# A graph-attention and expert layer on one core: planning the edge steps and projecting the nodes as one stage

## The chip, the cores and the metric

The kernel runs on one core of a Trainium2 chip. The metric is the device time of one execution in microseconds (us); of several runs the median counts.

## The reference

`x` holds 3125 nodes of 256 features, and 50,000 edges `src -> dst` come sorted by `dst`. The first half is a graph-attention layer on the layer-normed nodes:

```python
xn = (x - mean(x)) / sqrt(var(x) + 1e-5)                  # per node
Q, K, V = xn @ Wq + bq, xn @ Wk + bk, xn @ Wv + bv        # 8 heads of 32
s = (Q * K).sum(-1) / sqrt(32)                            # per node and head
alpha = leaky_relu(s[src] + s[dst], 0.2)                  # edges and self loops
a = softmax of alpha over the edges of each dst
attn = segment_sum(V[src] * a, dst)
h = batch_norm(xn + attn @ Wo + bo); h = batch_norm(h + relu(h @ W1 + b1) @ W2 + b2)
x = x + h
```

The second half sends each node to two of six experts of three layers each and adds the weighted result to `x`.

## The kernel before

Nodes lie in NT = 25 tiles of 128 rows (the last holds 53). Edges lie in 391 tiles of 128; an edge tile is worked on once for each node tile ("window") that its destinations touch, which gives STEPS = 416 steps in 26 batches of 16. The stages run one after the other, each in a block of its own that ends with all engines meeting: `plan_steps`, `project_nodes`, `run_steps`, `merge_attention`, `feed_forward`, `route_nodes`, `run_experts`. Each engine (PE is TensorE, DVE VectorE, ACT ScalarE, POOL GpSimd, SP SyncE, which issues most transfers) takes its instructions in the order in which they are written, and waits on semaphores; nothing reorders them.

`plan_steps` (line 264 on) finds which edge tile and which window each step has. SP first loads the edge indices, then all of `x` (`xN`, in the memory of `edges_x_rows`), then the weights `wqkv` and the `bias`. ACT issues eight small loads (`prevI`, `nextI`: the last and first destination of neighbouring edge tiles) and then clears `home`, the sums of attention, 7072 columns, with one copy of a zero. POOL writes number ramps (`iota`) and the identity matrix `ident`. DVE clears buffers, turns the ramps into constants, waits for the 14 index loads (`idx_in`), converts the indices, and computes for every step whether a tile has started (`started`). PE counts these with a product of ones (`psCount`, `counted`). From the count DVE makes the tile of each step and a 0/1 matrix `sel`. PE then picks, with four products against `sel`, four per-step tables (`psSel`: destinations, sources, neighbours, next destinations), which ACT and DVE copy out. In the same stage DVE takes the mean and variance of all 25 node tiles (`bn_stats`, `bn_aggr`), and ACT their root.

`project_nodes` (line 124 on) goes over the 25 tiles. ACT normalizes a tile (`xn`), PE transposes it (two 128x128 parts), ACT copies the transpose out of PSUM (`xnT_ring`, "evacuate"), POOL keeps a copy (`all_xnT`), PE multiplies it with `wqkv` (four products: 512 and 256 columns, two halves of depth, fp32), DVE adds the bias, multiplies queries with keys and sums per head ("heads", three instructions), SP stores the row block in `node_table`, ACT keeps the scores `s` (`keep_s`). The buffers `psT`, `psQKV`, `qkv`, `xnT_ring` are double: the product of tile j waits for heads of tile j-2, heads of tile j for the store and `keep_s` of tile j-2. The tiles run in loops of pairs.

`run_steps` follows: POOL gathers each step's 128 rows of `node_table` by the picked sources, one gather for each of the 416 steps, and DVE adds each step's sums into `home`.

Of the kernel before, what the change touches and what calls it, by code (L numbers as in the profile page):

```python
# [23 lines left out]
P = 128  # L24
N = 3125
D = 256
# [97 lines left out]
def project_nodes(nc, a, io, keep, nodes):  # L124

    xnT, sTab, ident = keep["xnT"], keep["sTab"], keep["ident"]
    xN, wqkv, bias, meanvar, rstd = (nodes[n] for n in ("xN", "wqkv", "bias", "meanvar", "rstd"))
    xn = a.sb("xn", [P, 2, D])
# [3 lines left out]
    offset = a.sb("offset", [P, NT])  # L132
    psT = [a.ps(f"psT{i}", [P, 512]) for i in range(2)]
    psQKV = [a.ps(f"psQKV{i}", [P, 1024]) for i in range(2)]

    chain = a.sem("dve_chain")
    xn_ready = a.sem("xn_ready")
    xnT_done = a.sem("xnT_transposed")
    xnT_ready = a.sem("xnT_ready")
    xnT_kept = a.sem("xnT_kept")  # L140
    offset_ready = a.sem("offset_ready")
    s_kept = a.sem("s_kept")
    act_passed = a.sem("act_passed")
    go = a.sem("pool_passed")
    qkv_done = a.sem("qkv_product")
    row_ready = a.sem("row_ready")
    row_out = [a.sem(f"row_out{i}") for i in range(2)]

    block = a.ctx.enter_context(nc.Block())

    @block.sync
    def _(sp):
        def store_row(j, k):
            sp.wait_ge(row_ready, j + 1)
            sp.dma_start(io["table"][bass.ds(j * P, P), :], qkv[:, k, 2 * D:]).then_inc(row_out[k], 16)

        in_pairs(sp, NT, store_row)
        sp.wait_ge(row_out[0], 16 * ((NT + 1) // 2))
        sp.wait_ge(row_out[1], 16 * (NT // 2))

    @block.gpsimd
    def _(pool):
        def keep_xnT(j, k):
            pool.wait_ge(xnT_ready, j + 1)
            apart(pool, go)
            nc.gpsimd.tensor_copy(xnT[:, :, bass.ds(j * P, P)],  # L166
                                  xnT_ring[:, k, :].rearrange("p (c n) -> p c n", c=DC)).then_inc(xnT_kept, 1)

        in_pairs(pool, NT, keep_xnT)

    @block.scalar
    def _(act):
        def normalize(j, k):
            if not isinstance(j, int) or j >= 2:
                act.wait_ge(xnT_done, j - 1)
                apart(act, act_passed)
            row = bass.ds(j, 1)
            nc.scalar.activation(xn[:, k, :], xN[:, row, :].rearrange("p a d -> p (a d)"), ACT.Identity,
                                 bias=offset[:, row], scale=rstd[:, row]).then_inc(xn_ready, 1)

        def evacuate(j, k):
            act.wait_ge(xnT_done, j + 1)
            if not isinstance(j, int) or j >= 2:
                act.wait_ge(xnT_kept, j - 1)
                act.wait_ge(qkv_done, j - 1)
            nc.scalar.copy(xnT_ring[:, k, :], psT[k][:, 0:D]).then_inc(xnT_ready, 1)  # L186

        def keep_s(j, k):
            act.wait_ge(row_ready, j + 1)
            apart(act, act_passed)  # L190
            nc.scalar.copy(sTab[:, bass.ds(j, 1), :].rearrange("p a h -> p (a h)"), qkv[:, k, 3 * D:]).then_inc(s_kept, 1)


        def step(j, k):
            evacuate(j, k)
            normalize(j + 2, k)
            keep_s(j - 2, k)
        act.wait_ge(offset_ready, 1)
        normalize(0, 0)
        normalize(1, 1)  # L200
        for j in range(2):
            evacuate(j, j)
            normalize(j + 2, j)
        with act.Fori(1, (NT - 3) // 2) as i:
# [1814 lines left out]
```

## Time and profile before

| | us |
|---|---|
| median of three runs (1087.52 to 1091.35) | 1090.78 |
| the profiled execution's own time | 1094.14 |
| its span in the trace | 1092.4 |

The profiled execution is 3.4 us above the median. Between its time and its span lie 1.74 us that the trace doesn't show. The profile is read in three views: busy time of each engine in stretches of the span; the instructions in order of time (start, duration, engine, line, what is written and read, how many are merged into the row, and in brackets the idle time before them with what ended it); and groups of like instructions with their mean duration.

### The profile page before, as it was taken

To read this page: it belongs to the slowest core of one execution; us is meant where nothing else is said; L and a number is where in the kernel's file an instruction comes from. 1 tells how busy PE (TensorE), PEld (TensorE's weight loads), DVE (VectorE), ACT (ScalarE), POOL (GpSimd) and SP (SyncE) were. 2 spreads that over 40 slices of the span, in tenths; PEclk is the share of its full clock that TensorE was granted. 3 is DMA by queue.
4 is the path that set the end of the run, shared out by engine and by line. 5 is a ranking of instruction groups with operands and counts; after the bars stand their busy time and mean duration, and the time that the engine had idled before them with its cause. 6 is when DMAs were issued, how large, how long until landed. Compare 5 with 4: busy or idle time off the path is not lost. (4 is left out here: it accounts for less than half of the span.)

```text
span 1092.4 us, 14804 instructions
## 1 busy us (share of the span) xinstructions
PE 810.8 (74%) x3650; PEld 520.1 (48%) x3650; DVE 690.3 (63%) x1805; ACT 513.3 (47%) x1267; POOL 541.9 (50%) x580
## 2 busy tenths in 40 slices
PE   3999357677777787776786783879986429999970
PEld 1555235444444554443443441434445328888850
DVE  6466558778787788787787887952238562222227
ACT  3332766566575665665665630212226324444430
POOL 0111677777777777777777721300000025777640
PEclk9999558889999788899899888889998759999995
DMA  5011663444344334334344310063002112223229
GB/s 175 20 50 50 170 203 106 109 110 108 107 110 110 107 108 110 106 109 108 107 110 108 108 44 0 1 210 110 0 1 77 44 29 66 95 92 98 87 63 348
DMA packets 61769, 105.78 MB, mean 97 GB/s; under 512 B 16361, under 2 KB 43006, under 8 KB 61694
## 3 DMA queue, kind: packets, MB, share of 16 engines
q0 software_dynamic: 25152, 70.42, 23.0%
q1 hardware_dynamic: 35674, 34.49, 9.6%
q8 instruction: 31, 0.51, 0.2%
q14 instruction: 44, 0.36, 0.1%
q10 hardware_dynamic: 868, 0.00, 0.0%
HBM read 87.94 MB, written 16.93 MB: 96 GB/s over the span
## 5 line engine op out<-in xcount | busy, mean ns | idle before, releaser
L589 POOL DMA_INDIRECT steps_rows<-node_table,plan_step_srcI x416 | 398.3, 957 | 135.4 <-issue 125.4
L972 PE MATMUL steps_psHome<-steps_rows,steps_hotHome 128*128 128x272 f32 x832 | 309.6, 486 | 63.1 <-DVE edges_home L758 32.4
L758 DVE TENSOR_TENSOR edges_home<-edges_home,steps_psHome 128x272 f32 x416 | 180.0, 433 | 97.4 <-PE steps_psHome L972 69.8
L972 PEld LDWEIGHTS steps_psHome<-steps_rows,steps_hotHome 128*128 128x128 f32 x832 | 155.5, 220 | 147.8 <-DVE edges_home L758 80.3
L633 ACT ACTIVATE steps_away<-plan_iota,plan_negRel 128x128 bf16<-128x128 f32 x416 | 132.0, 390 | 0.0
L837 DVE TENSOR_TENSOR steps_rows<-steps_rows,steps_psExp 128x1024 f32<-128x1024 f32 x104 | 126.2, 1214 | 0.3 <-ACT steps_psExp L660 0.3
L1803 POOL DMA_INDIRECT experts_xg<-x_rows,dense_gatherI x54 | 61.2, 1133 | 94.6 <-POOLq L1990 78.4
L668 ACT CAST steps_hotHome<-steps_hot 128x512 f32<-128x512 bf16 x104 | 64.2, 617 | 69.0 <-PE steps_psHome L972 69.0
L1809 POOL DMA_INDIRECT expert_rows<-experts_zo,dense_scatterI x54 | 53.5, 992 | 37.8 <-DVE experts_zo L1868 30.5
L252 PE MATMUL project_psQKV<-nodes_wqkv,project_xnT_ring 128*128 128x512 f32 (+1 forms) x200 | 69.9, 494 | 0.0
L636 ACT ACTIVATE steps_hot<-steps_away 128x512 bf16<-128x512 bf16 x104 | 65.5, 630 | 3.3
L654 ACT COPY steps_hotT<-steps_psHot 128x512 bf16<-128x512 bf16 x104 | 55.7, 586 | 18.8 <-PE steps_psHot L929 18.8
L1860 DVE COPY experts_wbuf<-dense_ew 128x1028 f32 x30 | 21.4, 717 | 64.3 <-ACT experts_h L1841 63.6
L1868 DVE TENSOR_TENSOR experts_zo<-experts_psE,dense_eb 128x256 f32<-128x256 f32 x54 | 22.8, 424 | 59.9 <-PE experts_psE L1926 59.9
L922 PE MATMUL steps_psJoin<-all_ident,steps_ss 128*128 128x128 f32 x26 | 9.6, 368 | 65.4 <-ACT steps_ss L644 65.4
L1841 ACT ACTIVATE experts_h<-experts_psB,experts_wbuf 128x256 f32<-128x256 f32 (+1 forms) x60 | 27.2, 453 | 65.3 <-PE experts_psB L1915 65.2
L166 POOL COPY all_xnT<-project_xnT_ring 128x256 f32 (+1 forms) x25 | 10.3, 414 | 90.5 <-ACT project_xnT_ring L186 90.5
L1915 PE MATMUL experts_psA<-experts_xgT,experts_wbuf 128*128 128x256 f32 (+1 forms) x240 | 53.6, 367 | 0.8 <-ACT experts_xgT L1829 0.8
L1926 PE MATMUL experts_psE<-dense_ew,experts_h 128*128 x216 | 52.1, 382 | 1.3 <-ACT experts_h L1841 0.5
L1915 PE MATMUL experts_psB<-experts_h,experts_wbuf 128*128 128x256 f32 (+1 forms) x240 | 52.5, 362 | 0.0
L1241 ACT ACTIVATE ffn_hidden<-ffn_psF,all_b 128x512 f32<-128x512 f32 (+1 forms) x28 | 17.7, 633 | 71.8 <-PE ffn_psF L1253 71.4
L1253 PE MATMUL ffn_psF<-all_xnT,all_w 128*128 (+2 forms) x112 | 47.1, 576 | 5.5 <-DVE all_xnT L1281 5.5
(330 smaller groups left out, 1268.8 us busy)
## 6 DMA issues: line engine op xcount, KB each, us to landing
steps_rows<-node_table,plan_step_srcI POOLq DMA_INDIRECT x416, 2.8
experts_z<-expert_rows SPq DMA_DIRECT2D x12, 512.0 KB, 8.1
node_table<-project_qkv SPq DMA_DIRECT2D x25, 132.0 KB, 1.7
edges_x_rows<-node_table SPq DMA_DIRECT2D x1, 3200.0 KB
edges_x_rows<-in_x_dram SPq DMA_DIRECT2D x1, 3072.0 KB
dense_xN<-in_x_dram SPq DMA_DIRECT2D x1, 3072.0 KB
dense_ew<-in_L_ffn_expert_w_dram SPq DMA_DIRECT2D x4, 768.0 KB
x_rows<-route_x SPq DMA_DIRECT2D x6, 512.0 KB, 2.9
```

The source lines that it names most:

```text
L252: last = nc.tensor.matmul(psQKV[k][:, lo:hi], xnT_ring[:, k, c * P:(c + 1) * P], wqkv[:, c, lo:hi], start=(c == 0), stop=(c == DC - 1))
L589: pool.indirect_dma_start(rows[b % RING][:, s, 0:ROW], None, io["table"], bass.IndirectOffsetOnAxis(plan["srcI"][:, b * SB + s:b * SB + s ...
L633: last = nc.scalar.activation(away[:, g % 2, s, :], plan["iota"][:], ACT.Abs, bias=plan["negRel"][:, bass.ds(x * SB + g * G + s, 1)])
L636: nc.scalar.activation(hot16[:, k, g, :, :], away[:, g % 2, :, :], ACT.Relu, bias=1.0, scale=-1.0).then_inc(hot_ready, 1)
L654: nc.scalar.copy(hotT[:, g % 2, :, :], psHot[g % 2][:]).then_inc(hotT_ready, 1)
L668: nc.scalar.copy(hotHome[:, g % 2, :, :], hot16[:, k, g, :, :]).then_inc(home_hot_ready, 1)
L758: nc.vector.tensor_tensor(h, h, psHome[(k * SB + s) % BANKS][:, 0:HOME], ALU.add).then_inc(home_added, 1)
L837: nc.vector.tensor_tensor(v, v, ex, ALU.mult).then_inc(msg_ready, 1)
L972: nc.tensor.matmul(psHome[(k * SB + s) % BANKS][:, 0:HOME], hotHome[:, s // G % 2, s % G, :], rows[k][:, s, :], start=True, stop=True).the ...
L1803: pool.indirect_dma_start(xg[:, i % GRING, b, :], None, io["x2"], bass.IndirectOffsetOnAxis(gatherI[:, col:col + 1], 0)).then_inc(gathered ...
L1809: pool.indirect_dma_start(io["mixed"], bass.IndirectOffsetOnAxis(scatterI[:, col:col + 1], 0), zo[:, i % 2, b, :], None).then_inc(zo_out[i ...
L1915: last = nc.tensor.matmul(ps[o][:, 0:slots], wbuf[:, i % 2, lo:lo + P], src[:, i % 2, c, 0:slots], start=(c == 0), stop=(c == DC - 1))
```

## The change

The two stages become one block, `plan_and_project`. `x` is loaded and its statistics are taken in four groups of tiles, 0 to 3, 4 to 11, 12 to 17, 18 to 24 (`XGROUPS`). The projection starts with the first group; the plan's work and the statistics of the later groups stand between its tiles, at tile numbers written out by hand. The loops of ACT, DVE and PE over the tiles are unrolled. `home` is cleared by a POOL memset instead of the ACT copy, before POOL's first copy of a transpose. The plan's products use two PSUM buffers (`psPick`) instead of five.

SP and POOL, whole:

```diff
     def _(sp):
+        sp.dma_start(xN[:, 0:4, :], x_tiles(0, 4)).then_inc(x_in[0], 16)
+        for n, w in enumerate(("Wq", "Wk", "Wv")):
+            sp.dma_start(wqkv[:, :, n * D:(n + 1) * D], ...).then_inc(w_in, 16)
+        sp.dma_start(xN[:, 4:12, :], x_tiles(4, 12)).then_inc(x_in[1], 16)
         sp.wait_ge(pads, 4)
         for name, t in (("src", srcI), ("dst", dstI)):
             ...
+        for n, b in enumerate(("bq", "bk", "bv")):
+            sp.dma_start(bias[:, n * D:(n + 1) * D], io[b].partition_broadcast(P)).then_inc(bias_in, 16)
+        sp.dma_start(xN[:, 12:18, :], x_tiles(12, 18)).then_inc(x_in[2], 16)
         sp.wait_ge(x_pad, 1)
         ...
-        sp.dma_start(xN[:, 0:NT - 1, :], ...).then_inc(x_in, 16)
-        ...
+        sp.dma_start(xN[:, 18:NT - 1, :], x_tiles(18, NT - 1)).then_inc(x_in[3], 16)
+        in_pairs(sp, NT, store_row)
     def _(pool):
-        nc.gpsimd.memset(zero[:], 0.0).then_inc(zero_ready, 1)
         nc.gpsimd.iota(tileI[:], ...).then_inc(iotas, 1)
         ...
         nc.gpsimd.affine_select(out=ident[:], ...).then_inc(ident_ready, 1)
+        nc.gpsimd.memset(home[:], 0.0)
+        in_pairs(pool, NT, keep_xnT)
```

ACT, DVE and PE, the order between the tiles:

```diff
     def _(act):
-        nc.scalar.copy(flat, bcast(zero[:, 0:1], [P, (NT + 1) * HOME]))
+        std(0)
+        normalize(0)
+        normalize(1)
+        for j in range(NT):
+            evacuate(j)
+            if j == 0:
+                std(1)
+            if j == 8:
+                std(2)
+            if j == 14:
+                std(3)
+            if j + 2 < NT:
+                normalize(j + 2)
+            if j >= 2:
+                keep_s(j - 2)
+            if j == 13:
+                act.wait_ge(picked, 1)
+                nc.scalar.copy(dst[:], psPick[0][:, 0:STEPS]).then_inc(dst_kept, 1)
...
     def _(dve):
...
+        dve.wait_ge(x_in[0], 16)
+        stats(0, 4)
+        variance(0)
+        offsets(0)
+        dve.wait_ge(x_in[1], 16)
+        stats(4, 12)
+        variance(1)
+        offsets(1)
+        dve.wait_ge(bias_in, 48)
+        for j in range(NT):
+            heads(j)
+            if j == 1:
+                convert_indices()
+            if j == 2:
+                keys()
+            if j == 3:
+                starts_of((0, 1))
+            if j == 4:
+                starts_of((2, 3))
+            if j == 5:
+                dve.wait_ge(x_in[2], 16)
+                stats(12, 15)
+            if j == 6:
+                stats(15, 18)
+            if j == 7:
+                variance(2)
+                tiles_of_steps()
+            if j == 8:
+                offsets(2)
+                selection((0,))
...
     def _(pe):
+        pe.wait_ge(ident_ready, 1)
+        transpose(0)
+        for j in range(NT):
+            if j + 1 < NT:
+                transpose(j + 1)
+            if j == 0:
+                pe.wait_ge(w_in, 48)
+            product(j)
+            if j == 6:
+                count()
+            if j == 12:
+                pe.wait_ge(sel_ready, 1)
+                pick(0, dstF[:, :, 0:P], P)
+            if j == 14:
+                pick(1, srcF[:], P)
+            if j == 16:
+                pe.wait_ge(dst_kept, 1)
+                pick(2, around[:], 96)
+            if j == 18:
+                pe.wait_ge(src_kept, 1)
+                pick(3, dstF[:, :, 1:P + 1], P)
```

`stats`, `variance`, `std` and `offsets` are the instructions that stood in the plan for all tiles at once, now for one group's columns; after `offsets(2)` DVE goes on in the same way with the rest of `sel`, the statistics of tiles 18 to 24 (at j = 11 to 14) and the copies of the plan (up to j = 17). `variance(g)` ends with `var_ready`, for which `std(g)` waits on ACT; `offsets(g)` waits on DVE for `std(g)`, and `normalize` of a group's first tile for `offsets(g)`.

Where the clearing of the sums stands, POOL's instructions before:

```order
L350 IOTA planning_headOfI 128x8
L351 IOTA planning_toHeadI 8x128
L352 MEMSET all_ident 128x128
L354 AFFINE_SELECT all_ident<-all_ident 128x128
L1974 UNCONDITIONAL_BRANCH
L161 UNCONDITIONAL_BRANCH
L166 COPY all_xnT<-project_xnT_ring 128x2x128 x2
```

and now, the memset of 7072 columns following the identity directly:

```order
L240 IOTA project_headOfI 128x8
L241 IOTA project_toHeadI 8x128
L242 MEMSET all_ident 128x128
L244 AFFINE_SELECT all_ident<-all_ident 128x128
L246 MEMSET edges_home 128x7072
L251 COPY all_xnT<-project_xnT_ring 128x2x128 x2
```

The branches between the two blocks are gone on POOL, and the memset stands ahead of the first kept transpose.

On DVE the instructions that follow its memsets, up to the first tile's statistics, are now:

```order
L339 TENSOR_SCALAR project_stepOfI<-project_stepOfI 128x16
L340 TENSOR_SCALAR project_headOfI<-project_headOfI 128x8
L341 TENSOR_SCALAR plan_to_head<-project_toHeadI 8x128
L342 CAST project_tileF<-project_tileI 98x4
L343 CAST project_stepF<-project_stepI 128x416
L344 CAST plan_iota<-project_iotaI 128x128
L346 TENSOR_SCALAR plan_of_step<-project_stepOfI 128x16
L347 TENSOR_SCALAR plan_of_head<-project_headOfI 128x8
L348 TENSOR_SCALAR project_bound<-project_stepF 128x416
L352 BN_STATS project_x_stats<-edges_x_rows 128x6 x4
```

Before, the same nine stood at the same place, and the index conversions, the plan and its products came ahead of the statistics.

On ACT the root of the variance of group 2 stands between the copy of the transpose of tile 8 and the normalization of tile 10; before, one root for all 25 tiles stood in the plan:

```order
L280 ACTIVATE project_xn<-edges_x_rows,project_offset,nodes_rstd 128x256
L292 COPY all_sTab<-project_qkv 128x8
L288 COPY project_xnT_ring<-project_psT 128x256
L272 ACTIVATE project_x_std<-project_x_var 128x6
L280 ACTIVATE project_xn<-edges_x_rows,project_offset,nodes_rstd 128x256
L292 COPY all_sTab<-project_qkv 128x8
L288 COPY project_xnT_ring<-project_psT 128x256
```

Everything below the root on ACT, the normalization of tile 10 first, now queues behind its wait.

## Rows read from the trace of the kernel before

**Rows 1.** Busy us of engines by stretch: PE, PEld, DVE, ACT, POOL, clock, DMA, GB/s

```profile
0.00:10.00 10.00, 0.00 (x0) 0.00 (x0) 3.31 (x20) 3.58 (x2) 1.89 (x13) 1.00 0.49 133
10.00:20.00 10.00, 2.83 (x6) 1.26 (x7) 6.73 (x22) 3.79 (x1) 0.00 (x0) 1.00 1.06 343
40.00:50.00 10.00, 10.00 (x38) 6.10 (x37) 6.50 (x11) 4.07 (x11) 1.67 (x4) 1.00 0.11 41
```

**Rows 2.** Instructions by time, the plan up to its products (start, duration, ...)

```profile
11.44 0.43 DVE L408 CAST planning_srcF<-planning_srcI 98x512 f32<-98x512 int32 x1 [7.00 <-DMA planning_nextI<-in_dst_dram]
...
14.36 1.57 PE L449 MATMUL planning_psCount<-planning_started,planning_ones 98*128 98x416 bf16 x4 [14.36 <-DVE planning_started L418]
...
18.74 5.91 PE L454 MATMUL planning_psSel<-planning_sel,planning_dstF 98*128 98x416 f32 x8 [2.82 <-DVE planning_window_of_step L424]
...
19.80 8.24 DVE L432 BATCH_NORM_STATS2 planning_x_stats<-edges_x_rows 128x6 f32<-128x256 f32 x25
...
27.75 2.96 PE L454 MATMUL planning_psSel<-planning_sel,planning_around 98*96 98x416 f32 x8
...
28.08 1.76 DVE L435 BATCH_NORM_AGGREGATE nodes_meanvar<-planning_x_stats 128x2 f32<-128x6 f32 x25
...
30.09 0.23 ACT L375 ACTIVATE planning_x_std<-planning_x_var 128x25 f32<-128x25 f32 x1 [3.59 <-DVE planning_x_var L437]
```

**Rows 3.** Instructions by time, the start of the projection

```profile
34.33 0.19 DVE L219 TENSOR_TENSOR project_offset<-nodes_meanvar,nodes_rstd 128x25 f32<-128x25 f32 x1 [3.06 <-PEq L1974]
...
34.77 1.09 ACT L178 ACTIVATE project_xn<-edges_x_rows,project_offset,nodes_rstd 128x256 f32<-128x256 f32 x2 [0.73 <-DVE project_offset L220]
...
36.39 4.16 PE L252 MATMUL project_psQKV<-nodes_wqkv,project_xnT_ring 128*128 128x512 f32 x8
...
40.61 2.75 PE L252 MATMUL project_psQKV<-nodes_wqkv,project_xnT_ring 128*128 128x512 f32 x8
```

**Rows 4.** Instructions by time, one tile in the loop: its product, its heads

```profile
63.02 2.75 PE L252 MATMUL project_psQKV<-nodes_wqkv,project_xnT_ring 128*128 128x512 f32 x8
63.18 0.96 DVE L230 TENSOR_TENSOR project_qkv<-project_psQKV,nodes_qkv_bias 128x768 f32<-128x768 f32 x1 [1.02 <-PE project_psQKV L252]
...
64.68 0.42 DVE L232 TENSOR_REDUCE project_qkv<-project_qk 128x8 f32<-128x256 f32 x1
```

**Rows 5.** Instructions by time, the end of the projection and the first gather

```profile
102.23 5.33 PE L252 MATMUL project_psQKV<-nodes_wqkv,project_xnT_ring 128*128 128x512 f32 x16
...
112.47 1.14 POOL L589 DMA_INDIRECT steps_rows<-node_table,plan_step_srcI  x1 [8.91 <-issue]
```

**Rows 6.** Costliest groups of the page: count, busy and mean ns, idle before

```profile
L589 POOL DMA_INDIRECT steps_rows<-node_table,plan_step_srcI x416 | 398.3, 957 | 135.4 <-issue 125.4
```

**Rows 7.** Instructions by time, the first 14 us

```profile
2.42 0.29 POOL L354 TENSOR_SCALAR_AFFINE_SELECT all_ident<-all_ident 128x128 f32<-128x128 f32 x1 [0.16 <-POOL all_ident L352]
...
2.88 0.31 DVE L397 TENSOR_SCALAR planning_stepOfI<-planning_stepOfI 128x16 int32<-128x16 int32 x1
...
4.07 0.37 DVE L406 TENSOR_SCALAR planning_bound<-planning_stepF 128x416 f32<-128x416 f32 x1
...
6.41 1.28 ACT L371 ACT_TABLE_LOAD   x1 [6.41 <-issue]
7.71 6.08 ACT L371 COPY edges_home<-planning_zero 128x7072 f32<-128x7072 f32 x1
```

**Rows 8.** Groups on POOL: its memsets of fp32

```profile
L1229 POOL MEMSET dense_xN<- 128x256 f32 x1 | 0.3, 312 | 15.4 <-POOLq L1980 15.4
...
L352 POOL MEMSET all_ident<- 128x128 f32 x1 | 0.2, 196 | 0.0
```

**Rows 9.** By time: DVE's L1184 without and with POOL beside it; POOL's slowest kind

```profile
719.91 0.17 DVE L1184 TENSOR_SCALAR ffn_norm_var<-ffn_norm_mv 128x2 f32<-128x2 f32 x1
...
813.34 0.37 DVE L1184 TENSOR_SCALAR route_norm_var<-route_norm_mv 128x2 f32<-128x2 f32 x1
813.41 0.12 POOL L1438 IOTA route_tileNoI<- 1x6 int32 x1
...
698.33 1.92 POOL L1092 TENSOR_TENSOR merge_selfp<-edges_x_rows,merge_expo 128x1024 f32<-128x1024 f32 x1 [4.65 <-DVE merge_attn L1158]
```

More of the change, by code:

```diff
@@ L161, in _ @@
[L161 to L204, printed above, removed]
-            step(i * 2, 0)
-            step(i * 2 + 1, 1)
-        for j in range((NT - 3) // 2 * 2, NT - 2):
-            step(j, j % 2)
-        for j in (NT - 2, NT - 1):
-            evacuate(j, j % 2)
-            keep_s(j - 2, j % 2)
-        for j in (NT - 2, NT - 1):
-            keep_s(j, j % 2)
@@ L382, in _ @@
+        keep_s(NT - 2)
+        keep_s(NT - 1)
     @block.vector
@@ L445, in _, with transpose @@
     @block.tensor
     def _(pe):
[L447 to L455 removed]
+        def transpose(j):
+            pe.wait_ge(xn_ready, j + 1)
+            if j >= 2:
+                pe.wait_ge(xnT_ready, j - 1)
+            for c in range(DC):
+                last = nc.tensor.transpose(psT[j % 2][:, c * P:(c + 1) * P], xn[:, j % 2, c * P:(c + 1) * P], ident[:])
+            last.then_inc(xnT_done, 1)
@@ new lines, in product, with count @@
+        def product(j):
+            pe.wait_ge(xnT_ready, j + 1)
+            if j >= 2:
+                pe.wait_ge(row_ready, j - 1)
+            for lo, hi in ((0, 512), (512, 768)):
+                for c in range(DC):
+                    last = nc.tensor.matmul(psQKV[j % 2][:, lo:hi], xnT_ring[:, j % 2, c * P:(c + 1) * P],
+                                            wqkv[:, c, lo:hi], start=(c == 0), stop=(c == DC - 1))
+            last.then_inc(qkv_done, 1)
+        def count():
+            pe.wait_ge(key_ready, TCH)
+            for k in range(TCH):
+                last = nc.tensor.matmul(psCount[:, 0:STEPS], ones[:], started[:, k, :], start=(k == 0), stop=(k == TCH - 1))
+            last.then_inc(counted, 1)
@@ new lines, in pick @@
+        def pick(n, rows, width):
+            for k in range(TCH):
+                last = nc.tensor.matmul(psPick[n % 2][0:width, 0:STEPS], rows[:, k, :], sel[:, k, :], start=(k == 0), stop=(k == TCH - 1))
+            last.then_inc(picked, 1)
+        pe.wait_ge(ident_ready, 1)
[8 more added lines that the diff above has]
+                count()
+            if j == 12:
+                pe.wait_ge(sel_ready, 1)
+                pick(0, dstF[:, :, 0:P], P)
+            if j == 14:
+                pick(1, srcF[:], P)
+            if j == 16:
+                pe.wait_ge(dst_kept, 1)
[3 more added lines that the diff above has]
+                pick(3, dstF[:, :, 1:P + 1], P)
```

291 lines of the change are left out of this document (147 added, 144 removed).

## The prediction

> **What bounds the kernel now.** I read the busy times by stretch first, to see which engine is idle where the change works. In the first 10 us TensorE does nothing, in the next 10 it is busy for 2.83 us, and from 40 on it is busy all of the time [rows 1]. So the stage has two parts with different limits: a plan that is a chain of waits across engines, and a projection bound by TensorE.
>
> Then I followed the plan in order of time. VectorE waits 7.00 us for the indices and goes on at 11.44; the count starts on TensorE at 14.36, the first pick at 18.74 [rows 2]. The statistics of all 25 node tiles (8.24 us, 1.76 us, a root) stand behind the plan on VectorE, so the root comes at 30.09 [rows 2]. The projection's first instruction follows at 34.33, after the engines met, its first product at 36.39, the second at 40.61 [rows 3]. From there a tile takes (63.02 - 40.61) / 8 = 2.80 us: the second product is tile 1's, the one at 63.02 tile 9's, and its row reads 2.75. Beside it VectorE needs 65.10 - 63.18 = 1.92 us for heads of the tile before, the end being that of the reduce [rows 3, 4]. VectorE has about 0.88 us left in each tile.
>
> The projection's last matmul ends at 102.23 + 5.33 = 107.56, and the first gather of the edge stage begins at 112.47, 4.9 us later [rows 5]. That stage is 416 gathers on GpSimd, (398.3 + 125.4) / 416 = 1.26 us apart, the idle time between them being issue and no wait [rows 6]. It starts when the projection is done and its pace doesn't depend on when, so a projection that ends earlier moves the end of the kernel by the same amount. What counts is the end of the last product, now 107.56.
>
> **The change part by part.** *The start.* TensorE's first product no longer waits for the plan, only for: group 0 of `x`, its statistics, root, offset, one normalization, one transpose. 0.5 MB of `x`, 0.75 MB of weights and 1 MB of `x` are now first in the queue; at the 343 GB/s that the transfers reach [rows 1] the three are in after about 7 us of transfer, and 1 to 2 us of start and landing on either side put the first at 4 to 5, the weights at 7 to 8, the third at 10 to 11. The ACT table load ends at 7.69 [rows 7].
>
> By these alone the statistics would start at 5. But VectorE must first do its nine constants (2.88 to 4.44) [rows 7], and beside these GpSimd now clears 7072 columns, from the end of the identity, 2.71 less 0.1 for a memset that is gone, so from 2.6. How long that takes the trace doesn't show. The steps between the memsets of 128 and 256 columns give (312 - 196) / 128 = 0.91 ns a column, 6.5 us with a fixed part; the longer one alone, with the same fixed part of about 0.1 us, 0.83, or 6.0 us [rows 8]. I take 6.2, an estimate, nearest to both. From above, GpSimd's slowest row, the two-input multiply at 1.92 us for 1024 columns [rows 9], would make 13.3 us.
>
> Does VectorE wait for it? VectorE's instruction L1184, a tensor_scalar of two columns, takes 0.17 us in one stage and 0.37 in another, where GpSimd writes ramps at the same moment. There it ends at 813.71, and that is 0.18 after the end of the ramp (813.53): as if it had begun only then [rows 9]. So an instruction that only writes, on GpSimd, held up a tensor_scalar on VectorE until it ended. I take it that the first constant waits for the whole clearing, until 8.8. The Trainium skill, SBUF — State Buffer, "Who interferes with whom", says that a copy, cast or tensor_scalar of VectorE in a two-port mode and a GpSimd instruction exclude each other for the whole of whichever came first. The small row agrees in its 0.20 us; by the rule the block is the 6.2 us of the clearing, without it the start would be that of the first rival. No run here shows so long a block yet.
>
> From 8.8 the path is: nine constants 1.56 (10.35); four statistics at 8.24 / 25 = 0.33 (11.7); four aggregations and the variance 0.5 (12.2); the root 0.23 and its handing over, 0.3 (12.5); reciprocal and two offsets, 0.7 (13.2); then, as before, from the first normalization at 34.77 to the first product at 36.39, 1.6 (14.8) [rows 2, 3, 7]. The weights are there by then.
>
> *The first product.* Before, it took 4.22 us up to the next (36.39 to 40.61), since TensorE had stood idle ahead of it: later it takes 2.8. Now TensorE comes from never having run. At half speed throughout it would need 2 x 2.6 + 0.2 = 5.4. The first pick, after such an idle start, was slow for all of its 5.91 us, where the third took 2.96 for as many passes [rows 2]. Between 4.2 and 5.4 I take 4.8: second product at 19.6, against 40.61. **Gain 21.0**, between 20.4 and 21.6.
>
> *The plan's products* now stand in TensorE's queue, which was the bound. A pick at full rate reads 2.96 [rows 2]. A row ends a little after TensorE has gone on: a product reads 2.75 where a period of 2.80, with two transposes of about 0.1 each, leaves it 2.6 [rows 4]. So a pick holds TensorE for about 2.8, four for 11.2, and the count, half of its slow 1.57 us, for 0.7 [rows 2]. **Loss 11.9**, between 11.5 and 14.
>
> *VectorE's plan work* costs nothing where it fits into the 0.88 us. The conversions up to `sel` are the 6.73 us of its stretch from 10 to 20 [rows 1], the statistics of 13 tiles 13 x 0.40 = 5.2, variances, offsets and copies some 4: an estimated 16 us over tiles 1 to 17, and the free time there is 17 x 0.88 plus the four picks' 11 us. In tiles 5 to 9 a piece is about 1 us, a little over the gap, and the double buffers carry the lag of some 0.4 us. Without that cover each us would be on the path.
>
> *The wait added on ACT.* After the copy of tile 8's transpose ACT waits for the variance of group 2, which VectorE takes after heads of tile 7. Behind that wait are queued the normalization of tile 10, `keep_s` and the copy of tile 9's transpose, for which TensorE waits. From the end of product 7: heads 0.2 + 1.92, lag 0.4, six aggregations and variance 0.63, root 0.3, normalization 0.6, `keep_s` 0.2, copy 0.4 make 4.65, handing over 0.2: 4.85. TensorE by itself would start product 9 at 2.8 + 0.4 = 3.2. **Loss about 1.5**, between 0 and 3, the upper end with a slow restart of TensorE as in [rows 3]. The same wait at tile 14 is covered by a pick (2.8 us) between the products, the one for group 1 by the slow first product.
>
> *At no cost:* ACT loses the 6.08 us clearing, which lay in idle time [rows 7]. POOL's kept transposes wait for the clearing until 8.8, and the first is wanted at 14.5. The meeting of the engines between the blocks is within the 21.0. The table store has the same queue; the input transfers ahead of it are over by about 16.
>
> **Sum.** 21.0 - 11.9 - 1.5 = 7.6 us earlier. The profiled execution took 1094.14 (span 1092.4), which becomes 1086.5; its own 3.4 us above the median I leave as they are, so the median goes from 1090.78 to **1083.2**.
>
> **The rivals.** *No block:* the clearing and the constants run side by side. Then the statistics start at 5, the root waits for the ACT table until 7.7, the offset is ready at 8.9 instead of 13.2, and all moves by 4.3: gain 11.9, 1078.9. For it: the small row is one case. Against: that match, to 0.01 us.
>
> *A slow clearing:* at the rate of [rows 9] it ends at 15.9, the rest as forecast, and the gain shrinks by 7.1 to 0.5: 1090.3. Halfway it is 1087. Against: two memsets, both near 0.9 ns.
>
> *VectorE becomes the bound,* the one that ends slower. If its plan work doesn't fit the gaps because heads, statistics and joins wait for ACT and TensorE in turn, the 16 us lie on the path: 16 - 7.6 = 8.4 slower, 1099.2. It decides from half on: 7.6 of the 16 us must be exposed. Against: in the loop VectorE has 25 x 1.92 + 16 = 64 us of work, TensorE 25 x 2.8 + 11.9 = 82.
>
> **How the numbers follow.** Forecast 0.58, no block 0.27, slow clearing or more waits of ACT's kind 0.09, VectorE bound 0.06. The forecast's own range, 1080.5 to 1086 by the ends of its terms (a gain of 5 to 10). The range of 8 in 10 takes in the first rival and the forecast's weak end: 1078 to 1086.8. A change of 0.5%, 5.45 us, is about the least that a measurement of this kernel tells from none. Faster by more: 0.86 of the forecast, nearly all of the first rival, a fifth of the third, together 0.79; slower 0.06; the rest, 0.15, is within 0.5%.
>
> **What would show it.** Right: a POOL memset of about 6 us from 2.6; VectorE's first constant ending with it; the first product near 15; the second near 19.6; a gap on TensorE of about 1.5 us ahead of the product of tile 9 with the root of group 2 behind it; products otherwise 2.8 apart; the first gather near 104.9. Wrong: constants done by 4.5 (first rival), a memset of 10 us or more (second), TensorE waiting for heads in most tiles from 5 to 12 (third), or an edge stage of other length than (398.3 + 125.4) us, in which case the gain is not handed on.

## The result, and the profile of the changed kernel

Beside seven runs of the kernel before (median 1088.67 us) the changed kernel took **1082.71 us** (median of seven, 1081.48 to 1084.74): ratio 0.9944, 95% interval 0.9927 to 0.9961, a gain of 6.1 us. In a second comparison it was 1086.36 against 1090.74, ratio 0.9964 (0.995 to 0.9977), a gain of 3.9. Together it is faster by some 4 to 6 us; the forecast was a gain of 7.6, to 1083.2.

The profiled execution took 1084.52 (span 1082.8). Its busy times by stretch, in the columns of [rows 1]:

```profile
0.00:10.00 10.00, 0.00 (x0) 0.00 (x0) 8.80 (x23) 0.07 (x1) 7.73 (x13) 1.00 0.79 242
10.00:20.00 10.00, 6.62 (x15) 3.66 (x16) 6.25 (x33) 4.42 (x10) 0.79 (x2) 1.00 0.93 236
40.00:50.00 10.00, 9.49 (x34) 5.44 (x33) 8.64 (x24) 3.94 (x14) 1.24 (x3) 1.00 0.13 42
```

TensorE is busy for 6.62 us of the second stretch instead of 2.83. From 40 on it has now a gap (9.49), and VectorE is busier by 2.14 us: that is the plan's work, which now runs beside the products. VectorE's 8.80 in the first stretch is mostly an instruction that is held up, as its start shows. These are the instructions by time (start, duration, engine, line) up to the second product; they answer [rows 2, 3, 7]:

```profile
2.62 5.99 POOL L246 MEMSET edges_home<- 128x7072 f32 x1
3.03 0.08 DVE L334 MEMSET plan_edgeBack<- 128x26 bf16 x1
3.10 5.55 DVE L339 TENSOR_SCALAR project_stepOfI<-project_stepOfI 128x16 int32<-128x16 int32 x1
4.95 4.95 ACTq L267 DMA_DIRECT2D project_nextI<-in_dst_dram  x4
9.33 0.37 DVE L348 TENSOR_SCALAR project_bound<-project_stepF 128x416 f32<-128x416 f32 x1
9.61 1.40 DVE L352 BATCH_NORM_STATS2 project_x_stats<-edges_x_rows 128x6 f32<-128x256 f32 x4
9.93 1.28 ACT L272 ACT_TABLE_LOAD   x1 [9.93 <-issue]
11.66 0.20 ACT L272 ACTIVATE project_x_std<-project_x_var 128x4 f32<-128x4 f32 x1 [0.45 <-DVE project_x_var L360]
12.51 1.09 ACT L280 ACTIVATE project_xn<-edges_x_rows,project_offset,nodes_rstd 128x256 f32<-128x256 f32 x2 [0.65 <-DVE project_offset L367]
14.47 5.19 PE L484 MATMUL project_psQKV<-nodes_wqkv,project_xnT_ring 128*128 128x512 f32 x8
19.72 2.75 PE L484 MATMUL project_psQKV<-nodes_wqkv,project_xnT_ring 128*128 128x512 f32 x8
```

The clearing on GpSimd lasts 5.99 us, to 8.61, and VectorE's first constant (L339, 16 columns; the same one took 0.31 in [rows 7]) is held until then and ends at 8.65. This is called the block below. VectorE's memset at 3.03, beside the same clearing, takes 0.08. The constants are done at 9.70, the first product starts at 14.47, the second at 19.72. ACT issues its small loads until 9.90, and the table of the root is there only at 11.21, 0.45 us ahead of the root: a limit close behind the one that holds.

In the loop, by time, the wait for the variance of group 2 (tile 8's product, VectorE's variance, ACT's root and what queues behind it, tile 9's product):

```profile
40.03 2.75 PE L484 MATMUL project_psQKV<-nodes_wqkv,project_xnT_ring 128*128 128x512 f32 x8
42.33 0.17 DVE L360 TENSOR_SCALAR project_x_var<-nodes_meanvar 128x6 f32<-128x6 f32 x1
42.54 0.21 ACT L272 ACTIVATE project_x_std<-project_x_var 128x6 f32<-128x6 f32 x1 [4.73 <-DVE project_x_var L360]
42.65 0.58 ACT L280 ACTIVATE project_xn<-edges_x_rows,project_offset,nodes_rstd 128x256 f32<-128x256 f32 x1
43.23 0.36 ACT L288 COPY project_xnT_ring<-project_psT 128x256 f32<-128x256 f32 x1
43.64 2.85 PE L484 MATMUL project_psQKV<-nodes_wqkv,project_xnT_ring 128*128 128x512 f32 x8
46.54 2.75 PE L484 MATMUL project_psQKV<-nodes_wqkv,project_xnT_ring 128*128 128x512 f32 x8
```

Tile 9's product starts 3.61 us behind tile 8's instead of 2.80: the stall is 0.81. It takes 0.10 longer itself (2.85), and tile 10's starts 2.90 behind it. The count, the first pick with what follows it, the last product and the first gather, by time, answer [rows 4, 5]:

```profile
36.30 0.87 PE L491 MATMUL project_psPick<-project_started,project_ones 98*128 98x416 bf16 x4
54.73 2.96 PE L496 MATMUL project_psPick<-project_sel,project_dstF 98*128 98x416 f32 x8
57.52 0.38 PE L475 MATMUL project_psT<-all_ident,project_xn 128*128 128x128 f32 x2
94.15 5.33 PE L484 MATMUL project_psQKV<-nodes_wqkv,project_xnT_ring 128*128 128x512 f32 x16
104.39 1.14 POOL L653 DMA_INDIRECT steps_rows<-node_table,plan_step_srcI  x1 [9.10 <-issue]
```

A pick holds TensorE for 57.52 - 54.73 = 2.79, four for 11.16, the count for 0.71. The last product ends at 99.48 against 107.56, and the gathers begin 8.08 us earlier. They are as many as in [rows 6]. The groups, with all that ended the idle time between the gathers, before and now:

```profile
L589 POOL DMA_INDIRECT steps_rows<-node_table,plan_step_srcI x416 | 398.3, 957 | 135.4 <-issue 125.4 <-PE steps_psHome L972 10.1
L653 POOL DMA_INDIRECT steps_rows<-node_table,plan_step_srcI x416 | 396.9, 954 | 135.5 <-issue 122.7 <-PE steps_psHome L1036 12.8
```

Busy and idle time together are 532.4 us where they were 533.7.

### The profile page after: what moved, and what is told of

Its sections match the earlier page's. It is cut to its first block and busy times, and to the rows that moved or that the text cites. A ratio compares the mean times of both kernels' runs of the same rounds, so it can differ in the third digit from the quotient of the medians.

```text
span 1082.8 us, 14510 instructions
## 1 busy us (share of the span) xinstructions
PE 811.9 (75%) x3650; PEld 520.9 (48%) x3650; DVE 696.5 (64%) x1817; ACT 504.5 (47%) x1268; POOL 545.8 (50%) x580
## 5 line engine op out<-in xcount | busy, mean ns | idle before, releaser
L653 POOL DMA_INDIRECT steps_rows<-node_table,plan_step_srcI x416 | 396.9, 954 | 135.5 <-issue 122.7
L484 PEld LDWEIGHTS project_psQKV<-nodes_wqkv,project_xnT_ring 128*128 128x128 f32 x200 | 37.2, 196 | 27.1 <-issue 25.5
```

Of the source, the lines that this page charges most:

```text
L484: last = nc.tensor.matmul(psQKV[j % 2][:, lo:hi], xnT_ring[:, j % 2, c * P:(c + 1) * P], wqkv[:, c, lo:hi], start=(c == 0), stop=(c == DC ...
L653: pool.indirect_dma_start(rows[b % RING][:, s, 0:ROW], None, io["table"], bass.IndirectOffsetOnAxis(plan["srcI"][:, b * SB + s:b * SB + s ...
```

## The experiments

Each was run beside the kernel before on its chip. "First gather" is its start in the trace of one profiled execution; a second profile of the changed kernel shows 104.0. "Both" stands for the two edits clearing by tile and small loads on SP.

| kernel | median us | ratio to before (95%) | first and second product | first gather |
|---|---|---|---|---|
| changed | 1082.71 | 0.9944 (0.9927 to 0.9961) | 14.47, 19.72 | 104.4 |
| clearing by tile | 1081.9 | 0.9921 (0.9895 to 0.9947) | 13.15, 17.92 | 102.6 |
| small loads on SP | 1082.54 | 0.9939 (0.9918 to 0.9961) | 14.47, 18.89 | 103.6 |
| both | 1080.65 | 0.9928 (0.99 to 0.9956) | 9.42, 16.65 | 101.4 |
| clearing on ACT again | 1089.36 | 0.9992 (0.9978 to 1.0006) | 19.94, 24.79 | 109.5 |
| half the clearing at the start | 1080.62 | 0.9917 (0.989 to 0.9944) | 11.54, 16.19 | 100.9 |
| root of group 2 one tile later | 1083.69 | 0.9938 (0.9916 to 0.996) | 14.47, 19.10 | 102.9 |
| both, roots later | 1080.64 | 0.9912 (0.9891 to 0.9932) | 9.46, 13.55 | 103.6 |
| one pick twice | 1087.44 | 0.9971 (0.9961 to 0.9981) | 14.47, 19.38 | 106.8 |
| both, `x` in smaller parts | 1080.85 | 0.9906 (0.9892 to 0.992) | 9.62, 13.95 | 98.8 |

**Does the clearing hold up the start?** The memset is cut into 26 pieces of 272 columns, one behind each of the 25 kept transposes and one at the end:

```diff
-        nc.gpsimd.memset(home[:], 0.0)
...
+            nc.gpsimd.memset(home[:, j, :], 0.0)
```

> The changed kernel, with GpSimd's clearing of 7072 columns cut into 26 pieces of 272, one behind each kept transpose. Theory (block, then ACT): the whole clearing held VectorE's constants until 8.65 us; without it they are done by about 4.7, but the root of group 0 then waits for ACT, which issues its eight small loads until 9.90 and loads its table until 11.21, against a root at 11.66 before. So the first product comes at 14.0 instead of 14.47 and the time is 1082.3, 0.4 below the changed kernel. Rival (the block alone, as the prediction's first rival had it): the first product comes near 10.2 and the time is about 1078.4. Rival (no block): nothing moves, 1082.7.

By time, constants, table load, root, product:

```profile
4.14 0.37 DVE L350 TENSOR_SCALAR project_bound<-project_stepF 128x416 f32<-128x416 f32 x1
9.05 1.28 ACT L274 ACT_TABLE_LOAD   x1 [9.05 <-issue]
10.34 0.20 ACT L274 ACTIVATE project_x_std<-project_x_var 128x4 f32<-128x4 f32 x1
13.15 4.72 PE L486 MATMUL project_psQKV<-nodes_wqkv,project_xnT_ring 128*128 128x512 f32 x8
```

The constants end at 4.51 instead of 9.70, so the clearing had held them up. But the root comes only 1.32 earlier, right behind the table load, which waits for ACT's small loads: the second limit takes over. The load begins at 9.05 here and not at 9.93, so the first product comes at 13.15 where 14.0 was expected.

**Are ACT's small loads that second limit?** The eight loads of `prevI` and `nextI` go from ACT's queue to the end of SP's, first with the whole clearing left in place, then with both edits:

```diff
+                sp.dma_start(prevI[lo - c * TC:hi - c * TC, c:c + 1], ends[lo - 1:hi - 1, :]).then_inc(idx_in, 16)
...
+                sp.dma_start(nextI[0:hi - lo, c:c + 1], starts[lo:hi, :]).then_inc(idx_in, 16)
...
-        act.wait_ge(pads, 4)
...
-                act.dma_start(prevI[lo - c * TC:hi - c * TC, c:c + 1], ends[lo - 1:hi - 1, :]).then_inc(idx_in, 16)
...
-                act.dma_start(nextI[0:hi - lo, c:c + 1], starts[lo:hi, :]).then_inc(idx_in, 16)
```

> The changed kernel, with the eight small index loads issued by SyncE behind the rows of x instead of by ACT ahead of everything; the clearing whole, as changed. Theory (block, then ACT): ACT's table load moves from 9.93 to about 1 us, but VectorE's constants still end at 9.70, so the root stays at 11.66 and the time at 1082.7, within 0.5. Rival (ACT's queue was the limit of the start): the root comes earlier by up to 2 us, 1080.7. Side effect to see: the small loads land by about 20 us and are wanted at 24.4, no cost.

Alone, by time:

```profile
0.82 1.28 ACT L271 ACT_TABLE_LOAD   x1 [0.82 <-PEq L2070]
11.66 0.20 ACT L271 ACTIVATE project_x_std<-project_x_var 128x4 f32<-128x4 f32 x1 [9.56 <-DVE project_x_var L359]
```

The table is loaded by 2.1, and the root still comes at 11.66, as in the changed kernel: with the clearing there, the loads are hidden. The second product is 0.83 earlier only because the first took 4.42 from its start to the next instead of 5.25.

> Both edits of the two runs before: clearing by tile, small loads on SyncE. Theory (block, then ACT): both limits of the start are gone; constants by 4.7, the statistics start when group 0 of x has landed, at about 5, the root is at about 7.0, the first product at about 9.8, 4.7 earlier, all of which is handed on: 1078.0. Rival (x or the weights land late): the first product waits for transfers, 12 or later, 1080 to 1082.7. Rival (given back later): the stage ends 4.7 earlier and the time falls by less than half of that.

With both, by time:

```profile
9.42 5.41 PE L485 MATMUL project_psQKV<-nodes_wqkv,project_xnT_ring 128*128 128x512 f32 x8
11.99 2.71 DVE L353 BATCH_NORM_STATS2 project_x_stats<-edges_x_rows 128x6 f32<-128x256 f32 x8 [4.56 <-DMA edges_x_rows<-in_x_dram]
15.62 0.21 ACT L273 ACTIVATE project_x_std<-project_x_var 128x8 f32<-128x8 f32 x1 [6.34 <-DVE project_x_var L361]
16.65 2.82 PE L485 MATMUL project_psQKV<-nodes_wqkv,project_xnT_ring 128*128 128x512 f32 x8
```

The first product moves from 14.47 to 9.42, 5.05 us for edits worth 1.3 and 0 alone: two waits side by side, of which only the later counts. The second product gains only 3.07, since a third limit turns up: tiles 4 to 11 land at 11.99, and the root of their group stands in ACT's order ahead of the copy that the second product needs. The expected 1078.0 missed that.

**The change undone in one part:** `home` cleared by an ACT copy of a zero again, in the merged stage.

```diff
+        nc.gpsimd.memset(zero[:], 0.0).then_inc(zero_ready, 1)
...
-        nc.gpsimd.memset(home[:], 0.0)
...
+        act.wait_ge(zero_ready, 1)
+        nc.scalar.copy(home[:].rearrange("p a d -> p (a d)"), bcast(zero[:, 0:1], [P, (NT + 1) * HOME]))
```

> The changed kernel with one part undone: the sums cleared by one ACT copy of 7072 columns again, at the place it had (behind the small loads), not on GpSimd. Theory: in the merged stage ACT is on the path of the start; table load to 11.2, copy of 6.08 us to 17.3, root at 17.5 instead of 11.66, first product near 20.3, all 5.8 later: 1088.5, about the time of the kernel before. VectorE's constants are then done by 4.7 and don't matter. Rival (the place of the clearing doesn't matter since it is hidden anyway): 1082.7.

By time, ACT's first instructions:

```profile
8.45 1.28 ACT L272 ACT_TABLE_LOAD   x1 [8.45 <-issue]
9.75 6.08 ACT L272 COPY edges_home<-project_zero 128x7072 f32<-128x7072 f32 x1
15.84 1.28 ACT L277 ACT_TABLE_LOAD   x1
17.13 0.20 ACT L277 ACTIVATE project_x_std<-project_x_var 128x4 f32<-128x4 f32 x1
```

In the separate stage this copy lay in idle time [rows 7]. In the merged one it stands ahead of the root, with a second table load behind it, and the root comes 5.47 us later. The ratio, 0.9992, leaves at most 0.2% of gain, though the first gather, at 109.5, is still 2 to 3 us earlier than in the kernel before. So nearly all that the merger gains hangs on the clearing being off ACT.

**Is the block as long as the memset?** With both edits, 13 of the 26 pieces are cleared at the start in one memset, the others behind the first 13 kept transposes.

```diff
+        nc.gpsimd.memset(home[:, 0:13, :], 0.0)
...
+            if j < 13:
+                nc.gpsimd.memset(home[:, 13 + j, :], 0.0)
```

> The eight small loads issued by SyncE, and the clearing in two: 13 of its 26 pieces (3536 columns) at the start as one memset, the others one by one behind the kept transposes. Theory (VectorE's first constant is held up for as long as the memset lasts): the memset takes about 3.0 us from 2.6 to 5.6, the first constant ends with it, the constants are done near 6.7, the root comes near 8.7 and the first product near 11.5, between the 9.4 of the kernel with no clearing there and the 14.5 of the whole clearing. Rival (the block isn't proportional, VectorE waits only for the start of a memset or a fixed time): constants done near 4.5 and first product near 9.4, or both as with the whole clearing.

By time:

```profile
2.62 3.04 POOL L256 MEMSET edges_home<- 128x3536 f32 x1
3.10 2.60 DVE L342 TENSOR_SCALAR project_stepOfI<-project_stepOfI 128x16 int32<-128x16 int32 x1
11.54 4.42 PE L487 MATMUL project_psQKV<-nodes_wqkv,project_xnT_ring 128*128 128x512 f32 x8
```

The memset ends at 5.66 and the constant at 5.70; in the changed kernel it was 8.61 and 8.65. The block is proportional. The first product, at 11.54, is where the theory had it. The second still comes before that of the kernel with both edits (16.19 against 16.65): there, the earlier start had ended in the third limit.

**The wait added on ACT.** `std(2)` one tile later, nothing else:

```diff
-            if j == 8:
+            if j == 9:
                 std(2)
```

> The changed kernel with the root of group 2 on ScalarE set one tile later, behind the copy of tile 9's transpose. Theory (the wait of ScalarE for the variance is all that holds TensorE at product 9): products 8 and 9 are 2.8 apart instead of 3.6, the first gather comes at about 103.6 instead of 104.4, the time is about 0.8 us less, 1081.9. Rival (the wait only moves one tile on, to the normalization of tile 11 and product 10): the 0.8 us turn up one tile later and the first gather stays at 104.4.

The products of tiles 8 and 9 by time:

```profile
39.41 2.75 PE L484 MATMUL project_psQKV<-nodes_wqkv,project_xnT_ring 128*128 128x512 f32 x8
42.22 2.75 PE L484 MATMUL project_psQKV<-nodes_wqkv,project_xnT_ring 128*128 128x512 f32 x8
```

They are 2.81 apart, and no later tile takes the stall over. From the second product to the first gather it is 102.85 - 19.10 = 83.75 us, against 104.39 - 19.72 = 84.67 in the changed kernel: the 0.92 less are the stall of 0.81 and the 0.10 behind it. The median (1083.69) cannot show that.

**The roots later in the kernel with both edits,** to take the third limit out:

```diff
-            if j == 0:
+            if j == 1:
                 std(1)
-            if j == 8:
+            if j == 9:
                 std(2)
```

> Small loads on SyncE, the clearing by tile, and ScalarE's roots of groups 1 and 2 each one tile later. With the two edits alone the first product stood at 9.42, but the second only at 16.65, since the root of group 1 waited for x and stood ahead of what product 1 needs. Theory (the order on ScalarE is what held the second product): it comes at about 14.8, the stall of 0.8 at product 9 is gone too, the first gather comes near 99 instead of 101.4, and the time is about 2.4 us less than with the two edits, 1078.3. Rival (x itself is the limit: tiles 4 to 11 land at 12.0, and what depends on them is late by any order): the gap goes from product 1 to product 2 or 4, the first gather stays within 0.8 of 101.4, and the time is about 1080.

By time, two transposes, the third and the fourth product; then the busy times of a stretch in the columns of [rows 1]:

```profile
17.54 0.44 PE L476 MATMUL project_psT<-all_ident,project_xn 128*128 128x128 f32 x2 [1.25 <-ACT project_xn L281]
19.57 5.46 PE L485 MATMUL project_psQKV<-nodes_wqkv,project_xnT_ring 128*128 128x512 f32 x8 [1.59 <-DVE project_qkv L378]
25.25 2.90 PE L485 MATMUL project_psQKV<-nodes_wqkv,project_xnT_ring 128*128 128x512 f32 x8
```

```profile
19.50:25.00 5.50, 5.43 (x9) 2.93 (x10) 2.56 (x7) 1.13 (x4) 0.66 (x2) 0.50 0.20 54
```

The second product came at 13.55, earlier than expected, and the stage still ended later, at 103.6: the rival was right that `x` is the limit, and its price was too low (it kept the first gather within 0.8 of 101.4). `x` landed at 13.17 here; its statistics stand on VectorE ahead of heads of the first tile, so TensorE waited twice (the brackets of the first two rows), and then ran at a granted clock of 0.50, the 1.2 GHz level, for one whole product (5.46 us). By the third product the lead was gone (19.57, and 19.53 with the two edits alone), by the fourth it was 2.9 us behind (25.25 and 22.33). The median, 1080.64, doesn't show that loss: the profiled execution, 1082.98, was the longest of six, the others 1079.96 to 1081.21, and `x` may have landed earlier in them.

**`x` in smaller parts.** With both edits, `x` is loaded as tiles 0 to 3, tiles 4 to 7, then the weights, then tiles 8 to 11, with a root for each of these groups; the root of tiles 12 to 17 stands one tile later.

```diff
-XGROUPS = ((0, 4), (4, 12), (12, 18), (18, NT))
+XGROUPS = ((0, 4), (4, 8), (8, 12), (12, 18), (18, NT))
...
+        sp.dma_start(xN[:, 4:8, :], x_tiles(4, 8)).then_inc(x_in[1], 16)
...
-        sp.dma_start(xN[:, 4:12, :], x_tiles(4, 12)).then_inc(x_in[1], 16)
+        sp.dma_start(xN[:, 8:12, :], x_tiles(8, 12)).then_inc(x_in[2], 16)
...
-        stats(4, 12)
+        stats(4, 8)
         variance(1)
         offsets(1)
+        dve.wait_ge(x_in[2], 16)
+        stats(8, 12)
...
+            if j == 0:
+                variance(2)
+                offsets(2)
```

> Small loads on SyncE, the clearing by tile, x loaded as tiles 0 to 3, tiles 4 to 7, the weights, then tiles 8 to 11, a root for each of these groups (the third between the heads of tiles 0 and 1), and the root of tiles 12 to 17 one tile later. Theory (behind the clearing and the small loads the next limits were the landing of tiles 4 to 11 and the order of the roots around them): first product at 9.4 to 9.9, the second four to five us behind it at about 14, no gap of TensorE before the count, no stall at product 9; first gather near 98, against 101.4 with the two edits alone and 100.9 with the half clearing; time about 1077.5. Rival (what is late is any order of VectorE's work, with the statistics of three groups ahead of its heads): TensorE waits for heads at products 2 or 3 as in the kernel with later roots, falls to half speed there, and the first gather stays between 101 and 104, time 1080 to 1081.

By time:

```profile
9.62 4.28 PE L493 MATMUL project_psQKV<-nodes_wqkv,project_xnT_ring 128*128 128x512 f32 x8
13.95 2.75 PE L493 MATMUL project_psQKV<-nodes_wqkv,project_xnT_ring 128*128 128x512 f32 x8
20.20 0.43 DVE L385 CAST project_srcF<-project_srcI 98x512 f32<-98x512 int32 x1 [1.21 <-DMA project_nextI<-in_dst_dram]
23.38 2.82 PE L493 MATMUL project_psQKV<-nodes_wqkv,project_xnT_ring 128*128 128x512 f32 x8 [0.86 <-DVE project_qkv L381]
```

The second product stands at 13.95 with no gap up to the fourth; the first gather, at 98.8, is 5.6 us ahead of the changed kernel's. One gap of 0.86 is left: the small index loads, now last in SP's queue, land at 20.2, and the conversion that waits for them holds up heads of tile 2. Measured on the same chip as the second comparison of the changed kernel (1086.36), it took 1080.85; its ratio, 0.9906, lies apart from that one's 0.9964.

**What a pick costs.** The second pick is done twice into the same place.

```diff
-            for k in range(TCH):
+            for k in list(range(TCH)) * (1 + twice):
```

> The changed kernel with the second of its four picks done twice into the same place (eight matmuls more, the result is the same). Theory (TensorE is the bound of the stage, so each pick holds it for 2.8 us and the next product begins that much later): the product behind it comes 2.8 later than in the changed kernel, the last product and the first gather 2.8 later, about 107.2 where the changed kernel shows 104.4; time about 2.8 us above the changed kernel's. Rival (TensorE has room there because VectorE, behind with its plan work, holds the products up anyway): the first gather moves by under 1 us.

By time:

```profile
62.79 5.75 PE L496 MATMUL project_psPick<-project_sel,project_srcF 98*128 98x416 f32 x16
68.38 0.38 PE L475 MATMUL project_psT<-all_ident,project_xn 128*128 128x128 f32 x2
```

From the pick to the next transpose 5.59 us instead of 2.79: all of it is on TensorE's path, and from the second product to the first gather it is 106.84 - 19.38 = 87.46, 2.79 more than in the changed kernel. By the ratios the time grew by 0.0007 with an uncertainty of 0.0017, that is 0.8 us, give or take 1.8: less than the 2.8, though not far outside.

**Where 2 us of the gain are.** The stage moved by 8.1 us, the time by 6.1 and 3.9 by the ratios. The kernel before was profiled twice more, and the changed one once, with runs beside:

> The kernel before, unchanged, profiled a second time. In the first profiled execution the first gather stood at 112.5 and the span ended 979.9 us later; that execution was 3.4 us above the median of its runs. Theory that 2 us of the start's gain are given back behind the projection: the first gather is again near 112.5 and the rest takes about 975.5 to 977.5, that is less than the 978.4 of the changed kernel. Rival, that nothing is given back and the difference of 8.1 us in the stage and 6.0 in the medians is the scatter of executions: the rest takes 978 to 980 again.

> The changed kernel, unchanged, in more rounds and profiled a second time. The stage moved by 7.1 to 8.1 us between the profiles of the two kernels and the medians by 6.0. If all that the stage gains reaches the end, the difference of the medians is 7 to 8 us, ratio 0.993 to 0.9935; if about 2 us are lost on the way, 5 to 6 us again, ratio near 0.9947. First gather near 104.4, the rest 976.5 to 978.5.

> The kernel before, unchanged, profiled a third time and timed against itself. Eleven profiles of merged kernels show the first gather at 98.8 to 109.5 and the span ending 976.5 to 980.8 us later; two of the kernel before show 112.5 and 111.5, and 979.9 and 977.3 us later. By the medians all merged kernels but one gain 1 to 4 us less than their first gather moved. Theory (some 2 us are given back behind the projection by all kernels of the merged stage): the rest of the kernel before is mostly 975 to 977, the ratio to itself 1.000. Rival (nothing is given back; the two profiles show the start of the kernel before later than it mostly is, or the timing has an offset): the first gather comes at 109.5 to 111, or the ratio is not 1 within 0.001.

The kernel before shows its first gather at 112.5, 111.5 and 111.6 (the indices landed up to 1.1 us earlier in the later two), so the stage moved by 7.7 on the means. From there to the end it took 979.9, 977.3 and 979.5; eleven executions of the ten merged kernels took 976.5 to 980.8, mean 978.0. Cut at an instruction at the start of each later stage (merging, feed-forward, routing, experts), the stretches of the two groups agree within 0.6 us in the mean. One trace stands apart: with `x` in smaller parts, routing took 82.5 us up to the first gather of the experts, where the other thirteen took 79.1 to 79.9. TensorE's granted clock reads 0.54 there from 813.5 to 818.5 and 0.67 from 828.5 to 833.5; in the kernel with both edits it reads 0.82 from 815 to 820 and 1.00 from 820 to 845. Whether every execution of that kernel has this, one profile doesn't tell. In the other traces no later stage grew.

The ratio of the kernel before to itself was 0.9995 (0.9983 to 1.0008), so the timing has no offset of 2 us. Still, all merged kernels but one (both edits with later roots) gained 0.7 to 4 us less, by their ratios, than their first gather moved; about 2 us in the mean. The times on record name a candidate that none of the three expectations has. The three profiled executions of the kernel before, 1094.14, 1090.57 and 1092.86, were long ones: the medians beside them were 1090.78, 1089.97 and 1090.49, so they lie 2.1 us above in the mean. The eleven of the merged kernels lie between 2.4 below and 2.3 above their medians, 0.1 below in the mean. So the traces make the difference of the kernels larger than the medians do, by about what is missing. In which part a shorter execution of the kernel before is shorter, no trace shows, and so the question **stays open**: three profiled executions of a kernel whose runs scatter by several us don't tell 2.

## Why the prediction came out as it did

*The bound and the start: right.* The forecast that TensorE's queue is the bound, and that each us of the start moves the first gather, held in the traces: from the second product to the first gather it is 84.67 to 84.75 us in the changed kernel and in the five that move its start alone (clearing by tile, loads on SP, both, clearing on ACT, half the clearing), whether that product stands at 16.19 or 24.79. The path was, forecast and measured: end of the clearing 8.8 and 8.61, constants 10.35 and 9.70, root over at 12.5 and 11.86, offsets 13.2 and 12.48, first product 14.8 and 14.47, second 19.6 and 19.72. The gain of the start was 40.61 - 19.72 = 20.89 for 21.0. Two small errors cancelled: the constants took 1.05 behind the block for 1.56, since three had waited together, and the first product 5.25 for the 4.8 chosen between 4.2 and 5.4. The closeness is partly luck. Four other executions whose first product starts at 14.47 took 4.42 to 4.91, and the two other traces of the kernel before have the second product at 39.63 and 39.68 instead of 40.61; on the means of all traces of the two kernels the start gained 20.45, at the low end of the forecast 20.4 to 21.6.

One reading of the edge stage was wrong in a detail: the idle time between gathers was called issue and no wait. The full rows show 10.1 us of waits for TensorE in it, and now 12.8. So the sum that was to show a stage of other length, 398.3 + 125.4, did change, to 396.9 + 122.7. But from the first gather's start to the last one's it is 523.9 before and 522.4 now, and 522.2 to 525.1 in all fourteen traces: the stage is as long as it was, within its scatter.

*The block: right,* and the step that decided most. An observation of 0.20 us [rows 9] was carried over to one of 6. The Trainium skill, SBUF — State Buffer, "Who interferes with whom", calls it an exclusive lock on a shared pair of ports; the run with half the clearing agrees over 2.60 us and the changed kernel over 5.55. The same section of the Trainium skill also says that an instruction of VectorE outside its two-port modes with at most one SBUF input doesn't contend with GpSimd; VectorE's memset at 3.03 agrees, with its 0.08 us. The runs show that the clearing holds the constant for as long as it lasts; the ports, and the mode in which VectorE ran the constant, no trace shows.

*The plan's products: right.* 11.16 + 0.71 = 11.87 for 11.9, and the doubled pick put its 2.79 on the path to the first gather; the medians show less of it.

*The wait on ACT: the mechanism right, its size not.* 0.81 for 1.5. From the end of product 7 (39.97) to product 9 it was 3.67 for the forecast 4.85: heads began at once, without the lag of 0.4, the root took 0.2 and not 0.3, the handings over were below 0.1, and normalization, `keep_s` and copy overlap at their ends (42.65 to 43.59, 0.94 where the rows' sum had 1.2). By itself TensorE would have started product 9 at 2.86 and not at 3.2. Taken one tile later the wait cost nothing.

*VectorE's plan work at no cost: right* here. TensorE's only gap in the loop is the one above. With an earlier start the transfers become a limit there: the 0.86 us gap with `x` in smaller parts is the conversion's wait for the late index loads.

*The sum and the time.* In the stage 20.89 - 11.87 - 0.81 - 0.10 = 8.11 (8.08 by the ends of the last products) for 7.6. The time, 1082.71 for 1083.2, agrees better than it should, and that is luck: 1083.2 was reckoned from 1090.78, and beside the changed kernel the one before took 1088.67. The stage gained 0.5 more than forecast, the kernel 1.5 less, and in the second comparison 3.7 less. That an earlier end of the projection "moves the end of the kernel by the same amount" is thus shown for the traces and not quite for the medians.

*The rivals.* "No block" was priced at 4.3 us; without the block the first product came 1.3 earlier. What failed there is the end of the table load at 7.69, taken from the kernel before [rows 7]: in the changed one ACT's small loads last until 9.90, and the table is there at 11.21. "A slow clearing" fell with the memset's 5.99 us, "VectorE the bound" with TensorE's 9.49 busy us from 40 to 50.

## To carry to other kernels

Work moved to an idle engine is free only if it doesn't lock out another engine: ahead of a chain that sets the start, a long GpSimd write belongs in pieces behind work that waits anyway. Where several waits end close together, taking away the latest gives back only the distance to the next; read all of them from the trace (here the constants, the table load and the landing of `x`) before pricing one. Starting TensorE earlier pays only as far as it can be kept fed.

## What was not expected of the hardware

ACT issued its eight small loads from 2.38 to 6.38 us in the kernel before, and from 2.11 to 9.90 in the changed one, the same loads: beside them SP issues other transfers. The merged kernel with the clearing on ACT had them issued by 8.43. What slows them was not tried.

In the kernel with later roots TensorE fell to the 1.2 GHz level after two short waits, of 1.25 and 1.59 us, and the clock column shows it (0.50 from 19.50 to 25). A single wait of 1.54 us, in the kernel with both edits, was followed by a product of 2.82 at 1.00. The first product of each merged kernel is slow as well (5.19 us in the changed one, against 2.75 for its second). Its weight loads take 0.34 us, as they do where the column reads 0.50, against 0.19 later; but from 14.40 to 19.70 the column reads 1.00. So the durations look like the lower level, and the column doesn't confirm it.
